# Wide attention on Trainium2: every fourth step, one of VectorE's two additions to the softmax sums goes to GpSimd

**Profiler page.** One profiled execution on the slowest core, in us unless ns is written; L12 is line 12 of the kernel. 1 busy time (PEld: TensorE's weight loads), 2 busy tenths in 40 slices (PEclk: granted clock), 3 DMA queues, 4 the chain that ended last, 5 costly groups with the idle time before them and its releaser, 6 DMA issues. The chain is left out here.

```text
span 4450.7 us, 74963 instructions
## 1 busy us (share of the span) xinstructions
PE 3846.9 (86%) x30130; PEld 1348.8 (30%) x30130; DVE 3488.4 (78%) x3656; ACT 2697.5 (61%) x4903; POOL 434.9 (10%) x316
## 2 busy tenths in 40 slices
PE   5888886678888877799999999999699688888787
PEld 2222222222222332233333333333244222222333
DVE  6999993399999537698988988987411699999288
ACT  2999994149999822244444444445233299999455
POOL 1000000000000005000000000000011100000066
PEclk6999997779999988899999999999799699999898
DMA  2000000120000001000000000000020200000020
GB/s 64 2 5 5 2 5 4 34 45 2 5 5 5 4 36 25 1 6 6 11 6 6 11 6 6 11 6 11 13 84 23 52 2 5 5 2 5 27 62 28
DMA packets 54764, 71.24 MB, mean 16 GB/s; under 512 B 20608, under 2 KB 32528, under 8 KB 53776
## 3 DMA queue, kind: packets, MB, share of 16 engines
q1 hardware_dynamic: 53856, 65.40, 5.6%
q10 hardware_dynamic: 576, 1.18, 0.1%
HBM read 55.41 MB, written 8.00 MB: 14 GB/s over the span
## 5 line engine op out<-in xcount | busy, mean ns | idle before, releaser
L678 DVE TENSOR_REDUCE att_tile_max<-psum 128x2 f32<-128x1024 f32 x1536 | 1745.5, 1211 | 40.4 <-PE psum L526 40.2
L662 ACT ACTIVATE att_probs<-psum 128x512 f32<-128x512 f32 x3072 | 1630.8, 597 | 112.1 <-PE psum L538 75.9
L557 PE MATMUL psum<-att_probs,v_ext 128*32 128x256 f32 x12288 | 983.5, 392 | 29.2 <-ACT att_o_sb L647 29.2
L1169 ACT ACTIVATE att_probs<-psum,exp_scale 128x512 f32<-128x512 f32 x1024 | 620.4, 689 | 572.7 <-PE psum L1066 572.7
L526 PE MATMUL psum<-k_all,q_all 24*128 24x512 f16 x3072 | 626.5, 405 | 248.5 <-DVE att_tile_max L678 186.5
L1188 DVE TENSOR_REDUCE att_tile_max<-psum 128x2 f32<-128x1024 f32 x512 | 626.9, 1224 | 188.6 <-PE psum L1047 180.3
L538 PE MATMUL psum<-q_all,k_all 26*128 26x512 f16 x3072 | 675.5, 388 | 3.8
L1217 DVE TENSOR_TENSOR att_sums<-att_sums,att_probs 128x1024 f32<-128x1024 f32 x448 | 558.7, 1250 | 22.0 <-ACT att_probs L1169 22.0
L1083 PE MATMUL psum<-att_probs,att_v_all 128*64 128x512 f32 x2048 | 495.5, 605 | 0.0
L526 PEld LDWEIGHTS psum<-k_all,q_all 24*128 24x128 f16 x3072 | 145.6, 91 | 930.6 <-DVE att_tile_max L678 843.4
L557 PEld LDWEIGHTS psum<-att_probs,v_ext 128*32 128x32 f32 x12288 | 244.7, 108 | 380.9 <-issue 314.2
(11 more groups left out here) (334 smaller groups left out, 3064.9 us busy)
## 6 DMA issues: line engine op xcount, KB each, us to landing
moe_gate<-gates_dram SPq DMA_DIRECT2D x64, 256.0 KB, 3.2
att_inverse_all<-inv SPq DMA_DIRECT2D x64, 128.0 KB, 2.9
moe_w<-in_l_w SPq DMA_DIRECT2D x24, 256.0 KB, 6.0
k_all<-k SPq DMA_DIRECT2D x36, 96.0 KB
q_all<-q SPq DMA_DIRECT2D x36, 96.0 KB
k<-proj_parts SPq DMA_DIRECT2D x12, 256.0 KB, 2.1
q<-proj_parts SPq DMA_DIRECT2D x12, 256.0 KB, 2.3
att_inverse_all<-inv SPq DMA_DIRECT2D x36, 64.0 KB
```

The costliest lines, as they stand in the source:

```text
L557: mm = nc.tensor.matmul(psum[32 * j:32 * j + 32, O_BANK, at], v_ext[:, kt, 4 * g + j, :], probs[:, 4 * (s % SLOTS) + j, at], start=kt == 0 ...
L662: nc.scalar.activation(probs[:, 4 * (s % SLOTS) + j, :], psum[:, bank(("score", s, j)), :], ACT.Exp, scale=float(8 ** -0.5) / HALF_SCALE * ...
L678: nc.vector.tensor_reduce(tile_max[:, (p // TT) % 2, j0:j0 + 2, i // CH, i % CH], psum[:, 2 * (n % 2):2 * (n % 2) + 2, :], AX.X, ALU.max). ...
L1169: nc.scalar.activation(probs[:, 4 * (s % SLOTS) + j, :], psum[:, bank(("score", s, j)), :], ACT.Exp, scale=exp_scale).then_inc(ring_taken, 1)
```

**Old kernel.**

| what | value |
| --- | --- |
| median of 3 runs | 4450.15 us (4446.69 to 4452.76) |
| profiled execution, its own time | 4452.48 us |
| span of the profiled execution | 4450.7 us |
| granted TensorE clock, mean over the span | 0.934 |
| busy: PE, DVE, ACT, POOL | 86%, 78%, 61%, 10% |
| wide attention at full load, 1846 to 3000 us: PE busy | 1149.48 of 1154.00 us, granted clock 1.00 |
| the same: DVE, ACT, POOL busy | 1032.95, 568.12, 57.57 us |
| `sums` additions on DVE | 480 of 128x1024, median 1.215 us, longest 2.314 us |

**Computes.**

```python
q = (x @ Wq).reshape(B, L, H, DH)          # H = 16, DH = 64
k = (x @ Wk).reshape(B, L, KV, DH)         # KV = 4
v = (x @ Wv).reshape(B, L, KV, DH)
q = q * cos + _rotate_half(q) * sin
k = k * cos + _rotate_half(k) * sin
qg = q.reshape(B, L, KV, G, DH)
attn = jnp.einsum('bqkgd,bskd->bkgqs', qg, k) * DH ** (-0.5)
attn = jax.nn.softmax(attn, axis=-1)
out = jnp.einsum('bkgqs,bskd->bqkgd', attn, v).reshape(B, L, H * DH)
return out @ Wo
```

**Patch.** In every step whose number leaves 3 when divided by 4, the addition with j = 2 is GpSimd's; all others stay VectorE's. Both engines add to the same `sums`, in order: each addition waits for that of the step before on the same half, whichever engine made it. A second semaphore counts GpSimd's additions, and the waits on all additions up to a step are now waits on both.

```diff
+        def pool_adds(s, j):
+            return j == 2 and s % 4 == 3
+
+        adds = [(s, j) for s in range(STEPS) for j in (0, 2) if s % TT]
+        dve_done = {add: sum(not pool_adds(*k) for k in adds[:n + 1]) for n, add in enumerate(adds)}
+        pool_done = {add: sum(pool_adds(*k) for k in adds[:n + 1]) for n, add in enumerate(adds)}
+
+        def added(eng, s, j):
+            if pool_adds(s, j):
+                eng.wait_ge(pool_added, pool_done[s, j])
+            else:
+                eng.wait_ge(dve_added, dve_done[s, j])
+
+        def added_through(eng, s):
+            eng.wait_ge(dve_added, dve_done[s, 2])
+            after(eng, pool_added, pool_done[s, 2])
...
             def sum_up(u):
-                pe.wait_ge(dve_added, adds_through(u * TT + TT - 1))
+                added_through(pe, u * TT + TT - 1)
...
                             last = old + 1 if old % TT == 0 else old
-                            act.wait_ge(dve_added, adds_through(last))
+                            added_through(act, last)
...
             def add_up(s, j):
-                if kt == 0:
+                if kt == 0 or pool_adds(s, j):
                     return
...
                 if kt > 1:
-                    dve.wait_ge(dve_added, adds_through(s - 1) - 1 + j // 2)
+                    added(dve, s - 1, j)
...
+            def add_up(s, j):                      # on GpSimd
+                u = s // TT
+                pool.wait_ge(ring_taken, entry["score", s, j + 1] + 1)
+                added(pool, s - 1, j)
+                at = 4 * (s % SLOTS) + j
+                nc.gpsimd.tensor_tensor(sums[:, u % 2, j:j + 2, :], sums[:, u % 2, j:j + 2, :],
+                                        probs[:, at:at + 2, :], ALU.add).then_inc(pool_added, 1)
+
             for s in range(STEPS):
+                if pool_adds(s, 2):
+                    add_up(s, 2)
                 if s > TT and s % TT == SCALE_STEP:
                     scale_out(s // TT - 1)
```

More of the change, by code:

```diff
@@ L962, in wide_attention @@
         dve_added = sem("dve_added")
+        pool_added = sem("pool_added")
         o_copied = sem("o_copied")
@@ L989, in unit_of @@
             return u % G, u // G, s % TT
-        def adds_through(s):
-            return 2 * (s // TT * (TT - 1) + s % TT) if s >= 0 else 0
+        def pool_adds(s, j):
[11 more added lines that the diff above has]
+            after(eng, pool_added, pool_done[s, 2])
         block = ctx.enter_context(nc.Block())
```

**Outcome.** Change in run time: +0.20%.

The kernel with the change took 4457.05 us (median of 20 runs, 4450.76 to 4460.93), the kernel before 4447.81 us (20 runs measured beside them, 4442.67 to 4452.76): a ratio of 1.0020 with a 95% interval of 1.0013 to 1.0027, so 6 to 12 us slower. The two profiled executions differ by 8.2 us in their spans (4458.9 and 4450.7 us).

What follows compares the result with a forecast made beforehand. The prediction took TensorE to set the time where the change acts. From 4450 us it added 12 us for paying steps and took off 4 us given back: 4458 us, 8 in 10 between 4448 and 4472.

Steps and rivals of the forecast that it cites:

- nearly even chances: Whole kernel: faster by over 0.2% 0.07, within 0.2% 0.48, slower by over 0.2% 0.45.
- TensorE sets the time: Wide attention: TensorE waits for VectorE only 16 times, so taking 64 additions off VectorE wins at most 7.5 us.
- A meeting: VectorE's next addition falls inside GpSimd's and takes 2.21 us instead of 1.22; TensorE's step takes 5.40 us instead of 5.00.
- The forecast's own subtraction: Delay of 1.0 us uses up 0.5 us between the maximum's end and the product needing its banks; 0.4 us lost.
- A side remark: In a wide-attention step, VectorE's addition before GpSimd's was said to end at 2456.90, half a microsecond after the exponentials.
- Which steps pay: Additions of steps 7 and 15 pay, except in the last 19 steps: 29 times 0.40 us, 12 us; steps 3 and 11 free.
- a smaller meeting at the scaling: Step 9, said to cost nearly all of the 7.5 us before, shrinks after a delayed step 8: 3 us given back.
- 1 us for step 13: Behind step 12, where VectorE is fullest, 1 us given back.
- The strongest way to the other side: Step 8's delay hides step 9's in every unit and step 15's lies in VectorE's slack: not slower, 4448 us.

Runs made afterwards that it cites:

- the spare additions: Kernel before, all additions on VectorE, plus 64 GpSimd additions of 128x1024 into a tile nobody reads, started at the change's moments: 4456.43 us against 4449.46.

**Why the prediction was right.**

The forecast was 10 us slower than the 4448 us now measured for before, 8 us slower than the time then known; the change made the kernel 9.2 us slower (4447.81 to 4457.05 us, ratio 1.0013 to 1.0027). The forecast gave nearly even chances to staying within 0.2% and to being slower by more; the measured ratio, 1.0020, lies on that line.

**The main cause.** GpSimd's addition of 128x1024 takes 2.35 us and starts when VectorE's addition before it ends. VectorE's next addition falls inside it and takes 2.17 us instead of 1.22, the maximum behind that one ends late, and TensorE, which may not write those PSUM banks before, waits. TensorE's waits for VectorE rose from 16 (7.5 us) to 42 (14.6 us); 29 of the 42 stand at the end of the two steps of each unit that a meeting delays, 8 and 16, which became 0.37 to 0.38 us longer each. What shows it is not the overlap alone. With the additions cut in eight pieces that end later, VectorE's took 1.51 us and the kernel 4448.16 us, against 4449.46 for the kernel before. With the same additions started 2.6 us later, where VectorE is busy with a maximum (and the one of step 11 left where it was), the kernel took 4447.44 us against 4449.81 for the kernel before. With GpSimd additions that nobody needs, put at the places of the change in the kernel before, it took 4456.43 us against 4449.46.

**TensorE sets the time, so the relief of VectorE is worth little.** The forecast set 7.5 us, TensorE's waits for VectorE in the stage, as the most that could be won. This held. With the 64 additions left out of both engines the stage was 1.1 us shorter, although VectorE had 78 us less to do; 5.6 us of the waits stayed.

**A meeting costs 1.0 us on VectorE and 0.4 us on TensorE.** This was read from the one place where the kernel before already had it, GpSimd's scaling in step 9. It held in size: 0.95 us longer (2.17 against 1.22) and 0.37 to 0.38 us in a step, where 0.40 had been set. The forecast's own subtraction, 1.0 us of delay less 0.5 us of slack, does not give its 0.4. The maximum in fact began 0.86 us later in the step (4.10 against 3.24 us after the step's start), and 0.86 less 0.5 gives nearly that. A side remark of the forecast was off and bears on nothing: VectorE's addition ends 1.5 us after the exponentials (2455.43 and 2456.90), not half a microsecond.

**Which steps pay.** The forecast said that the additions of steps 7 and 15 pay, 29 times, and those of steps 3 and 11 are free, since the matmuls of the sums and of the output projection stand before the next product. The addition of step 7 runs in step 8, that of step 15 in step 16, which is step 0 of the next unit. Steps 8 and 16 gave 5.62 and 5.20 us, 10.8 together for the 12 set, in exactly 29 places. Steps 4 and 12 were free in every unit but the first, where there is no earlier unit's sum or projection to make; there they gave 0.75 us. That was missed. Free does not mean that the engines did not meet: VectorE's addition took 2.17 us in step 4 of the units and 1.47 to 1.48 us in step 12 (of all but the first), and no step became longer by it.

**What comes back.** 3 us had been set for a smaller meeting at the scaling and 1 us for step 13, where VectorE is fullest. They measured 2.7 and 1.3 us. The forecast put nearly all of TensorE's 7.5 us of waits before down to the scaling; that was misread: 14 waits with 4.9 us stand there, and the other two, 1.33 us each, in the first steps of the stage, where the change altered nothing. That a late step 8 shrinks the meeting is borne out in the sum: steps 9 and 10 gave back 2.7 us in the change and 3.4 with the spare additions, and 0.4 to 1.9 us in the four kernels in which step 8 kept its 5.00 us. How much falls to it in one unit is open: single steps moved between -0.50 and +0.49 us, so the size of this term was met in part by luck.

**The strongest way to the other side,** that the delays hide in VectorE's slack, did not happen: the slack was 0.5 us for a delay of 0.9.

So the terms were 10.8 and 0.75 us lost, 2.7 and 1.3 us given back: 7.6 us in the stage, for the 8 us forecast. The medians differ by 9.2 us, with an interval of 6 to 12 us, in which 7.6 lies.

**What to carry to other kernels.**

Before an operation on SBUF tiles is moved from VectorE to GpSimd, look at what VectorE does during the new, longer one: the price is the wait of its next operation on SBUF tiles (here `tensor_tensor`, `scalar_tensor_tensor` and `tensor_scalar` were held, `tensor_reduce` was not), and whether it counts depends on the slack of what stands behind that one. Place GpSimd's work over operations of VectorE that read PSUM, or cut it into pieces shorter than the slack; either took away the whole loss here. Then look at what GpSimd does next: with the later start of all 64 additions, the addition of y behind one of them slipped onto two small VectorE operations, and the kernel stayed at 4457.68 us. And if another engine sets the time, as TensorE did here with 99% busy, the relief is worth only that engine's waits, which can be read before anything is built.

**What the runs showed of the hardware.**

VectorE and GpSimd wait for each other by whole instructions. VectorE's 1.22 us addition took 2.17 us behind a 2.35 us instruction of GpSimd, and 1.51 us behind one of eight pieces. GpSimd's piece that began within VectorE's addition took 1.44 us instead of 0.45, so the wait goes both ways. While GpSimd's addition of 2.35 us was under way, maxima that read PSUM kept their 1.23 us: 45 of them lie wholly inside one in the kernel after. The Trainium skill says the same on its page "SBUF — State Buffer", section "SBUF: two separate sides": the port pair that the two engines share "is an exclusive lock, not a bandwidth split", held for the whole instruction, and a VectorE operation with two SBUF inputs takes part in it when GpSimd's reads SBUF. The traces of this case agree, with the 2.17, 1.51 and 1.44 us above.

What had not been expected is that size is no protection. In the kernel that started all of GpSimd's additions later, a `tensor_scalar` of 16 columns, with one SBUF input, took 1.00 us, and a `scalar_tensor_tensor` of 16 columns 1.20 us, where each took 0.17 us before. A `tensor_reduce` with one SBUF input of 64 columns, just ahead of them and within the same GpSimd addition, kept its 0.22 us. The Trainium skill says on the same page, section "Who interferes with whom", that a VectorE operation with a single SBUF input waits for GpSimd only if it runs in a mode that uses both ports; which mode the `tensor_scalar` ran in no run here shows.

Cutting GpSimd's addition in eight made it dearer for GpSimd: its busy time in these additions rose from 150.3 to 260.0 us over the kernel, of which 47 waits for VectorE of 1.0 us each make some 46 us. It cost nothing here, since GpSimd had the time.
